# One fp32 expansion of node rows becomes three bf16 products, their rows kept in DRAM

**Profiler page.** The page is one execution under the profiler, slowest core; times in us unless marked ns, Lnnn a source line. Parts: engine busy times, 40 slices in busy tenths (PEclk is TensorE's granted clock), DMA queues, the critical chain, the costliest instruction groups (busy, mean ns, idle before and its releaser), DMA issues. The chain is left out here.

```text
span 2273.3 us, 41272 instructions
## 1 busy us (share of the span) xinstructions
PE 2086.9 (92%) x11567; PEld 1612.8 (71%) x11568; DVE 1583.7 (70%) x4230; ACT 1287.8 (57%) x3499; POOL 1362.3 (60%) x1434
## 2 busy tenths in 40 slices
PE   6789999999999999999999866899999999999997
PEld 4556666666666666666666556898888888888886
DVE  6589899999889899998898897534334333343342
ACT  3567778877777777777777654532322332322322
POOL 2277777777777777777777400255555555555554
PEclk9989999999999999999999955999999999999999
DMA  8755655555555555555556596422222222222221
GB/s 232 216 156 160 172 161 160 171 170 150 170 161 161 169 155 169 168 155 167 165 156 170 196 300 205 38 32 36 33 32 35 35 32 37 32 33 37 32 34 27
DMA packets 164047, 279.61 MB, mean 123 GB/s; under 512 B 36737, under 2 KB 115362, under 8 KB 163779
## 3 DMA queue, kind: packets, MB, share of 16 engines
q0 software_dynamic: 66720, 149.75, 28.6%
q1 hardware_dynamic: 88618, 121.01, 16.7%
q10 hardware_dynamic: 8568, 7.25, 1.0%
HBM read 240.94 MB, written 36.97 MB: 122 GB/s over the span
## 5 line engine op out<-in xcount | busy, mean ns | idle before, releaser
L646 POOL DMA_INDIRECT arena<-h_tab,src x880 | 921.0, 1047 | 321.6 <-issue 256.0
L1611 ACT ACTIVATE arena<-psum,arena 128x128 f32<-128x128 f32 x840 | 240.1, 368 | 566.3 <-PE psum L1551 566.3
L800 PE MATMUL psum<-arena 128*128 128x256 f32 x1760 | 486.8, 400 | 4.3 <-DVE arena L891 4.3
L821 PE MATMUL psum<-arena 128*128 128x264 f32 x1760 | 476.1, 394 | 0.9 <-DVE arena L923 0.9
L1551 PEld LDWEIGHTS psum<-arena 128*128 128x128 f32 x3360 | 386.2, 193 | 51.8 <-DVE arena L1634 27.1
L1551 PE MATMUL psum<-arena 128*128 128x128 f32 x3360 | 404.6, 279 | 12.9 <-DVE arena L1634 7.4
L1585 PE MATMUL psum<-arena 128*128 x1680 | 384.4, 382 | 1.0 <-issue 0.2
L800 PEld LDWEIGHTS psum<-arena 128*128 128x128 f32 x1760 | 315.4, 192 | 92.7 <-issue 52.4
L821 PEld LDWEIGHTS psum<-arena 128*128 128x128 f32 x1760 | 321.1, 190 | 55.6 <-ACT arena L720 2.2
L891 DVE SCALAR_TENSOR_TENSOR arena<-arena,a_dst,psum 128x512 f32<-128x512 f32 x440 | 323.6, 735 | 50.5 <-PE psum L800 37.0
L1585 PEld LDWEIGHTS psum<-arena 128*128 128x128 f32 x1680 | 310.9, 190 | 47.5 <-issue 7.7
(11 more groups left out here) (225 smaller groups left out, 1949.7 us busy)
## 6 DMA issues: line engine op xcount, KB each, us to landing
arena<-rel_list SPq DMA_DIRECT2D x110, 512.0 KB, 5.3
arena<-in_W SPq DMA_DIRECT2D x16, 1024.0 KB, 12.3
arena<-h_tab,src POOLq DMA_INDIRECT x880
arena<-ea_slots SPq DMA_DIRECT2D x440, 27.0 KB
arena<-in_x SPq DMA_DIRECT2D x12, 896.0 KB, 8.8
h_tab<-arena SPq DMA_DIRECT2D x6, 924.0 KB, 4.2
out_rows<-arena SPq DMA_DIRECT2D x5, 896.0 KB, 5.1
xn<-arena ACTq DMA_DIRECT2D x5, 896.0 KB, 6.9
```

Of the source, the lines that this page charges most:

```text
L646: pool.indirect_dma_start(rows[:, s % RING, k, :], None, d.h_tab[:, :], bass.IndirectOffsetOnAxis(ap=c.src[:, s * U + k:s * U + k + 1], ax ...
L800: last = nc.tensor.matmul(ps[:, HDT + x, y * UE:(y + 1) * UE], hj[:, (s // 2 * 2 + y) % HJ, x * P:(x + 1) * P], oht[:, half % OT, (u + y) ...
L821: last = nc.tensor.matmul(ps[:, AGG + a % 2, 0:HS], oh[:, a % OH, k, :], rows[:, a % RING, k, :], start=(k == 0), stop=(k == U - 1))
L1611: last = nc.scalar.activation(hT[:, b, h * P:(h + 1) * P], ps[:, UP + 2 * b + n, h % 4 * P:(h % 4 + 1) * P], ACT.Gelu, bias=b1_now[:, b, h ...
```

**Timings so far.**

- time, median of 3 runs: 2279.22 us (2273.67 to 2281.05)
- the profiled execution: its own time: 2275.08 us
- the profiled execution: its span: 2273.3 us
- TensorE busy over the span: 2086.9 us (92%)
- Vector, ScalarE, GpSimd busy: 1583.7 us (70%), 1287.8 us (57%), 1362.3 us (60%)
- from 300 to 700 us: GpSimd in row gathers: 309.79 us (297 gathers), DMA share 0.58, 164 GB/s
- from 700 to 1150 us: TensorE, Vector, ScalarE busy: 423.82, 405.83, 350.06 of 450 us; granted clock 1.00
- from 80 to 90 us and from 1290 to 1300 us: no row gather
- store of one group to h_tab: 924.0 KB, 4.2 us from issue to landing

**Computes.**

```python
h = (layernorm(x) @ W.T).reshape(n, H, D)          # 6250 x 8 x 32
alpha = einsum('ehd,hd->eh', h[src], a_src) + einsum('ehd,hd->eh', h[dst], a_dst)
enc = relu(edge_attr @ edge_W.T + edge_b).reshape(-1, H, D)
alpha = alpha + sum(enc * h[dst], axis=-1)
alpha = where(alpha >= 0, alpha, 0.2 * alpha)
attn = softmax of alpha over the edges of one target
out = segment_sum(h[src] * attn[..., None], dst) + bias
x = x + out                                        # then the experts
```

**Change tried.** Every fp32 row of `h` is written as the sum of three bf16 numbers (first part, the rest's first part, and what remains). They are stored to a new DRAM table `h_parts`, for groups 0 to 4 in `prepare` (GpSimd copies, Vector subtracts) and for groups 5 and 6 in the first 14 steps of `edges` (ScalarE copies). Per slot, SyncE reads the tile's address from the slot list and loads the three parts, 128 x 768 bf16, where ScalarE copied 128 x 256 fp32 within SBUF before. The one-hot matrix for the expansion is bf16 and has its own buffer beside the fp32 list that it is made from. `expand` has three bf16 products for one fp32 product. The rest of the diff merges semaphores.

```diff
-RING, RENC, HJ, OH, OT, EB = 20, 5, 4, 4, 3, 3
+RING, RENC, HJ, OH, OT, EB = 20, 5, 8, 4, 3, 3
 LAG = 2 * CS + 2
+EARLY = 5
...
+        h_parts = c.arena[:, REST_AT + EA_WORDS:REST_AT + EA_WORDS + GT * PARTS * HD // 2].bitcast(BF16).rearrange("p (k t n) -> p k t n", k=GT, t=PARTS)
+        h_of = lambda i: h_all[:, i * GT * HS:(i + 1) * GT * HS].rearrange("p (k n) -> p k n", k=GT)[:, :, 0:HD]
+        h_rest = lambda i: x_all[:, i * GT * IN:(i + 1) * GT * IN].rearrange("p (k n) -> p k n", k=GT)
...
+            for i in range(EARLY):
+                pool.wait_ge(h_copied, (i + 1) * GT + 2)
+                if i:
+                    pool.wait_ge(c.parts_stored, 16 * i)
+                pool.tensor_copy(h_parts[:, :, 0, :], h_of(i)).then_inc(split, 1)
+                pool.wait_ge(split, 4 * i + 2)
+                pool.tensor_copy(h_parts[:, :, 1, :], h_rest(i)).then_inc(split, 1)
...
+            def parts_of_rows(i):
+                sp.wait_ge(split, 4 * i + 4)
+                to = d.h_parts.rearrange("p (j n) t -> p j (n t)", j=J)[:, i * GT:(i + 1) * GT, 0:PARTS * HD]
+                sp.dma_start(to, h_parts.rearrange("p k t n -> p k (t n)")).then_inc(c.parts_stored, 16)
...
             tables(0)
             tables(1)
+            parts_of_rows(0)
+            parts_of_rows(1)
             tables(2)
             sp.wait_ge(rel_made, 1)
             sp.dma_start(d.rel[1:1 + SG * P, :].rearrange("(g p) e -> p g e", p=P), rel).then_inc(rel_stored, 16)
             attributes(0)
+            parts_of_rows(2)
             tables(3)
             sp.wait_ge(rel_stored, 16)
             sp.wait_ge(zeros_stored, 64)
             with nc.allow_non_contiguous_dma(reason="last target of the slot before"):
                 sp.dma_start(prev, d.rel[0:SG * P, UE - 1:UE].rearrange("(g p) e -> p (g e)", p=P)).then_inc(prev_loaded, 16)
             attributes(1)
+            parts_of_rows(3)
             tables(4)
-            sp.wait_ge(links_made, 3)
+            sp.wait_ge(links_made, 6)
             sp.dma_start(d.link.rearrange("(g p k) e -> p g (k e)", p=P, k=U), link.rearrange("p (g e) -> p g e", g=SG)).then_inc(c.links_stored, 16)
             attributes(2)
+            parts_of_rows(4)
             tables(5)
             attributes(3)
             for n in range(6, len(cuts)):
                 tables(n)
-            sp.wait_ge(t_loaded, 16)
+            sp.wait_ge(c.parts_stored, 16 * EARLY)
+            sp.wait_ge(t_moved, 32)
...
+            def row_rest(i):
+                dve.wait_ge(split, 4 * i + 1)
+                nc.vector.tensor_tensor(h_rest(i), h_of(i), h_parts[:, :, 0, :], ALU.subtract).then_inc(split, 1)
+
+            def last_of_rows(i):
+                dve.wait_ge(split, 4 * i + 3)
+                nc.vector.tensor_tensor(h_parts[:, :, 2, :], h_rest(i), h_parts[:, :, 1, :], ALU.subtract).then_inc(split, 1)
...
                     normalise(i, k)
+                    if k == 2 and i >= 2:
+                        row_rest(i - 2)
+                    if k == 5 and i >= 2:
+                        last_of_rows(i - 2)
...
+        oht = take(OT * 4 * UE // 2).bitcast(BF16).rearrange("p (b e) -> p b e", b=OT)
+        hj = take(HJ * PARTS * HD // 2).bitcast(BF16).rearrange("p (b n) -> p b n", b=HJ)
+        h_rest = take(GT * HD).rearrange("p (k n) -> p k n", k=GT)
+        h_parts = take(GT * PARTS * HD // 2).bitcast(BF16).rearrange("p (k t n) -> p k t n", k=GT, t=PARTS)
+        h_of = lambda i: h_all[:, i * GT * HS:(i + 1) * GT * HS].rearrange("p (k n) -> p k n", k=GT)[:, :, 0:HD]
+        at, end = H_AT + J * HS, ACC_AT
         renc = take(RENC * 2 * 512).rearrange("p (b x e) -> p b x e", b=RENC, x=2)
-        oht = take(OT * 4 * UE).rearrange("p (b e) -> p b e", b=OT)
+        rel = take(OT * 4 * UE).rearrange("p (b e) -> p b e", b=OT)
         ea = c.ea
-        hj = take(HJ * HD).rearrange("p (b n) -> p b n", b=HJ)
-        assert at >= XB_AT + XB * GT * IN
+        at = XB_AT + XB * GT * IN
         rows = take(RING * U * HS).rearrange("p (r k n) -> p r k n", r=RING, k=U)
...
             def targets(half):
                 if half >= OT:
-                    sp.wait_ge(hd_done, 4 * (half - OT + 1))
-                    sp.wait_ge(first_kept, (half - OT) // 2 + 1)
-                sp.dma_start(oht[:, half % OT, :].rearrange("p (s e) -> p s e", e=UE), d.rel[1 + half * 4:1 + half * 4 + 4, :].partition_broadcast(P)
+                    sp.wait_ge(oht_made, half - OT + 1)
+                sp.dma_start(rel[:, half % OT, :].rearrange("p (s e) -> p s e", e=UE), d.rel[1 + half * 4:1 + half * 4 + 4, :].partition_broadcast(P)
                              ).then_inc(rel_loaded[half % OT], 16)
+
+            def nodes(half):
+
+                js = load_words(nc, c.slot_j[0:1, half * 4:half * 4 + 4], mybir.EngineType.SP)
+                sp.wait_ge(c.parts_stored, 16 * (min(half * 4 + 3, J - 1) // GT + 1))
+                if half >= 2:
+                    sp.wait_ge(hd_done, 4 * (half - 1))
+                for u in range(4):
+                    sp.dma_start(hj[:, (half * 4 + u) % HJ, :].rearrange("p (n t) -> p n t", t=PARTS), d.h_parts[:, ds(js[u], HD), :]).then_inc(hj_loaded[half % 2], 16)
+
+            def parts_of_rows(i):
+                sp.wait_ge(split, 4 * (i - EARLY) + 4)
+                to = d.h_parts.rearrange("p (j n) t -> p j (n t)", j=J)[:, i * GT:(i + 1) * GT, 0:PARTS * HD]
+                sp.dma_start(to, h_parts.rearrange("p k t n -> p k (t n)")).then_inc(c.parts_stored, 16)
...
             targets(0)
             attributes(0)
+            nodes(0)
             targets(1)
             attributes(1)
+            nodes(1)
             targets(2)
+            attributes(2)
             sp.wait_ge(ends_listed, 2)
             sp.dma_start(d.ends.rearrange("(g p q) -> p g q", p=P, q=4), c.ends).then_inc(c.links_stored, 16)
             sp.wait_ge(c.links_stored, 32)
             links(0)
             links(1)
             for half in range(2, HALVES):
-                attributes(half)
                 if half + 1 < HALVES:
+                    attributes(half + 1)
                     targets(half + 1)
+                if half in (3, 5):
+                    parts_of_rows(EARLY + (half - 3) // 2)
+                nodes(half)
                 if half % 2 == 0 and half >= 4:
...
-            def node_rows(s, js):
-
-                if s >= HJ:
-                    act.wait_ge(hd_done, (s - HJ) // 2 * 2 + 2)
-                nc.scalar.copy(hj[:, s % HJ, :], h_all[:, ds(js[s % CS], HD)]).then_inc(hj_made, 1)
+            def first_of_rows(i):
+
+                if i > EARLY:
+                    act.wait_ge(c.parts_stored, 16 * i)
+                nc.scalar.copy(h_parts[:, :, 0, :], h_of(i)).then_inc(split, 1)
+
+            def second_of_rows(i):
+                act.wait_ge(split, 4 * (i - EARLY) + 2)
+                nc.scalar.copy(h_parts[:, :, 1, :], h_rest).then_inc(split, 1)
...
-            js = load_words(nc, c.slot_j[0:1, 0:CS], mybir.EngineType.Activation)
-            node_rows(0, js)
-            node_rows(1, js)
             for t in range(STEPS):
                 a = t - LAG
                 for ch in due(t, 2):
@@ -762,10 +822,10 @@
                     relu(t // 2)
                 if t < SLOTS and t % CS == 1:
                     first_edge(t // CS)
-                if t + 2 < SLOTS:
-                    if (t + 2) % CS == 0:
-                        js = load_words(nc, c.slot_j[0:1, t + 2:t + 2 + CS], mybir.EngineType.Activation)
-                    node_rows(t + 2, js)
+                if t in (1, 9):
+                    first_of_rows(EARLY + t // CS)
+                if t in (4, 12):
+                    second_of_rows(EARLY + t // CS)
...
                 if u == 0 and x == 0:
                     pe.wait_ge(oht_made, half + 1)
-                if x == 0:
-                    pe.wait_ge(hj_made, s + 2)
+                if u == 0 and x == 0:
+                    pe.wait_ge(hj_loaded[half % 2], (half // 2 + 1) * 4 * 16)
                 if s >= 2:
                     pe.wait_ge(prod_made, s - 1)
                 for y in range(2):
-                    last = nc.tensor.matmul(ps[:, HDT + x, y * UE:(y + 1) * UE], hj[:, (s // 2 * 2 + y) % HJ, x * P:(x + 1) * P],
-                                            oht[:, half % OT, (u + y) * UE:(u + y + 1) * UE], start=True, stop=True)
+                    for n in range(PARTS):
+                        last = nc.tensor.matmul(ps[:, HDT + x, y * UE:(y + 1) * UE], hj[:, (s // 2 * 2 + y) % HJ, n * HD + x * P:n * HD + (x + 1) * P],
+                                                oht[:, half % OT, (u + y) * UE:(u + y + 1) * UE], start=(n == 0), stop=(n == PARTS - 1))
                 last.then_inc(hd_done, 1)
...
             def select(half):
 
                 dve.wait_ge(rel_loaded[half % OT], (half // OT + 1) * 16)
+                if half >= OT:
+                    dve.wait_ge(hd_done, 4 * (half - OT + 1))
```

(74 more changed lines are left out.)

**Forecast.** The prediction took GpSimd's row gathers, 1.35 us each, to bound the edge stage. From 2,279 us it added 20 us for a later start of the gathers and took off 8 us of waiting: 2,291 us, range 2,258 to 2,312 us.

**Outcome.** Change in run time: +7.1%.

The changed kernel takes 2439.37 us (median of 8 runs, 2426.68 to 2441.78), the kernel before 2275.20 us (median of 8). The ratio is 1.0708, 95% interval 1.0687 to 1.0730: it is 164 us slower, where 2291 us was forecast, 12 us above the 2279 us that the forecast started from.

A forecast was written before the change was run, and what follows sets the result against it.

The forecast's parts named there:

- GpSimd's gathers set the pace of the edge stage, not the busier TensorE: Edge stage: TensorE, 95% busy, isn't the bound alone; GpSimd issues 880 row gathers, 2.70 us a slot.
- the relief of TensorE: Edge stage, expansion: 1.09 us of fp32 a slot becomes about 0.6 us in bf16, 0.5 us less, off GpSimd's chain.
- 1,182 us for all gathers: Edge stage: 1.35 us a gather, 2.70 us a slot, given as 1,182 us for all 440 slots.
- 95% for TensorE: Edge stage: TensorE is 95% busy at full granted clock, so it looks like the bound.
- The new loads don't delay anything: Edge stage: the waiting comes back only if 196 KB a slot of new loads don't delay gathers; no cost counted.
- A gather costs 1.35 us whatever TensorE does, and 8 to 10 us of waiting can come back: Edge stage: gathers stay at 1.35 us; GpSimd's wait for TensorE's aggregation can shrink, some 10 us at most, 8 counted.
- the way to a faster kernel: Edge stage: 1.35 us a gather falls to the start's 1.25 us, giving about 2,211 us; chance of faster 0.24.
- The ring of casts, subtractions and stores delays the first gather by 20 us: Preparation: five groups pass one buffer in series, GpSimd copies, Vector subtracts, then store; four turns delay gathers about 20 us.
- A turn: Preparation: one group through the buffer takes about 15 us, where the preparation spends 9 to 10 us a group.

**Why the prediction was wrong.**

The forecast was 2291 us, 12 us above the 2279 us it started from; the measured time is 2439 us, 164 us above the 2275 us measured beside it. The main cause is the place of the new loads of node rows in SyncE's queue: with two small loads moved behind them, and nothing else changed, the time fell by 74 us. A second loss shows once this one is mended: GpSimd's gathers are longer than in the kernel before, and work put on TensorE takes 46 us of it back. Of the last 44 us, 32 us are the later start of the gathers. Below, "the mended kernel" is the changed kernel with the two loads moved, 2365 us.

- **GpSimd's gathers set the pace of the edge stage, not the busier TensorE: right.** With one of a slot's two gathers left out the mended kernel fell from 2365 to 2225 us, and a slot from 2.79 to 2.45 us, while Vector was busy 781.62 of 800 us. So the relief of TensorE could bring nothing directly. The relief was also smaller than forecast: the expansion went from 1.09 us a slot to 299.9 / 334 = 0.90 us, where the forecast said 0.6. (The forecast's 1,182 us for all gathers is a slip: 440 slots of 2.70 us are 1,188 us, and from the first gather to the last the kernel before takes 1189.3 us. Its 95% for TensorE is 423.82 of 450 us, 94%. Neither changes its sum.)
- **The new loads don't delay anything: the step that failed.** The forecast made it a condition ("if the 196 KB a slot of new loads don't delay gathers"), gave it no price and looked at bytes alone. The bytes are harmless: with nearly all node rows left out the mended kernel took 2359.38 us, with them 2365.02. But the rows of a chunk's second half stood in SyncE's queue behind the wait of two small link loads, about 10 us, while the buffer holds the rows of only 8 slots. TensorE stood still 4.3 us in every chunk of 8 slots, and in 1,000 us the gathers waited 129.7 us for its aggregation, where the forecast let the 9.1 us of before shrink. With the links asked for one half later, the same work took 74 us less.
- **A gather costs 1.35 us whatever TensorE does, and 8 to 10 us of waiting can come back: failed too, in sign.** The waiting grew, as just said. And once it is gone, GpSimd's gathers are longer with a relieved TensorE. In the kernel before, with half of the fp32 products left out and nothing else changed, they went from 1,047 to 1,085 ns and the kernel from 2275 to 2308 us. In the mended kernel, with four idle products a slot put in, they went from 1,093 to 999 ns and the time from 2365 to 2319 us. The forecast knew that the interval could depend on the other engines (1.25 us alone, 1.35 us in the stage) but priced only its shrinking, as the way to a faster kernel. In the changed kernel itself the gathers are short (1,029 ns); the loss is hidden there behind the waiting.
- **The ring of casts, subtractions and stores delays the first gather by 20 us: the mechanism was right, the size was off.** The first gather starts at 124.97 us instead of 92.38, 32.6 us later; with the splitting left out it starts at 94.01 us. A turn takes 14.6 to 16.4 us, as forecast (15 us), but not by the forecast's terms: the casts take 1.7 us instead of 2.5, and in two of the four turns the cast waits for projected rows and not for the buffer. Two things were left out. ScalarE copies the last projected rows at 115.1 us instead of 88.8 us, 26.3 us later, where the forecast had 20: Vector has ten subtractions of 2.0 us more to do, and a cast on GpSimd holds up Vector's operation beside it (1.64 us instead of 0.40), which the forecast had at nothing. And from there to the first gather it takes 9.9 us instead of 3.6 us. These 6.3 us the forecast didn't count either; the last tables are stored behind a store of parts and a held-back table, which the order of the queue suggests as the reason and no run separates.

By the runs the steps add up: 2439.4 to 2365.0 us by the order of the queue, to 2318.6 us by idle work on TensorE, to 2274.9 us by the rest. By the profiles, the first gather of the kernel with the idle products is 32.1 us later than that of the kernel before, and the stretch from the first to the last is 7.2 us longer. The splitting had 42.6 us in its own run.

Why a relieved TensorE makes gathers longer is seen in when they start. At the place in every chunk where Vector rescales the sums, a gather that starts about 0.1 us behind the start of Vector's message products takes 1.8 us; one that starts 0.4 us ahead of it or 0.9 us behind it takes about 1 us. Vector does the same operations at the same distance in either case. None of 38 such places had a long gather in the kernel before, all 36 had one with half of its expansion left out, 34 of 36 in the mended kernel, and none of 37 with the idle products. Vector's busy share doesn't tell it: from 400 to 1200 us it is 722.13 us in the kernel before, 690.10 us in the mended kernel with its longer gathers, and 731.74 us with the idle products, where they are shortest. What stays open is why the gathers settle at just this moment when TensorE has less to do, and which part of a gather it is that Vector holds up. That these places alone make the loss is not shown by a run that moved only them.

**What to carry to other kernels.**

A load put into an in-order queue gets all waits ahead of it, so write down for each new load what stands ahead of it and how many steps its buffer reaches; bytes come second. Find the engine that sets the pace by what others wait for, here gathers of GpSimd with 60% busy, and ask of any relief of another engine how it shifts the work that competes with the pacing one: two engines that disturb each other do so by the moment at which their operations meet. Where a split or a cast is prepared through one buffer by three engines in turn, count the turns and compare with the stage's own rhythm before placing it there.

**What the runs showed of the hardware.**

- Less work on TensorE made the kernel slower (2307.82 against 2274.90 us, nothing else changed), and idle work made it faster (2318.57 against 2365.02 us). The lever between them is the length of GpSimd's indirect DMA instructions, 0.95 us for most and up to 1.98 us beside some of Vector's operations.
- The length goes by the start: beside the same operations of Vector at the same distance, a gather took 0.94 or 1.04 us (start 0.38 us ahead of Vector's message products or 0.87 us behind their start) or 1.79 us (start 0.12 us behind it).
- It works the other way round as well: beside a cast of 1.68 us on GpSimd, a Vector operation of 0.40 us took 1.64 us.
- A DMA of 192 KB at an address from a register takes SyncE about 0.5 us to issue (four in 2.03 us), one of the 27 KB attribute loads 0.73 us (four in 2.90 us). A half's loads so keep SyncE busy for over 5 us (2.90, 0.44 and 2.03 us), which counts once they are urgent.
- 70 GB/s more of loads (157 against 228 GB/s, DMA share 0.54 against 0.75) left the gathers at 1.09 us.
